# Mixture-of-experts results scatter-added into a residual copy in DRAM, in place of slot stores and gathers

## The diff under test

The routing weights times half the gate are kept as a row of 16 per token, appended to the stored normed row, so that a gather brings them with it. VectorE picks from each gathered row the weight of the block's expert. ScalarE multiplies with it while it copies the result out of PSUM (the factor 0.5 is in the weight). The residual, with the shared expert in it, is written to a DRAM tensor x_d once before the blocks, and GpSimd adds each block's 128 rows to it with an indirect DMA that accumulates; rows of empty slots go to 128 spare rows. An accumulate is issued only when the one before it has landed, and four gathers are issued ahead of the first. After the first mixture x_d is read back into xres, after the second it is copied to the output. The token list holds numbers one higher than before, so that an empty slot can be told from token 0; two lists are made from it.

```diff
+        "dump": p[:, None] + NTOK + 1,
...
-        xg = [sb(f"xg{i}", [P, H]) for i in range(2)]
+        xg = [sb(f"xg{i}", [P, H + E]) for i in range(2)]
...
@@ sync
+                sp.dma_start(hd[m].rearrange("(i p) h -> p i h", p=P)[:, :, H:H + E], cw[:, :, :]).then_inc(q("cw_st"), 16)
...
-                def store(b):
-                    sp.wait_ge(q("ob_rdy"), b.n + 2)
-                    sp.dma_start(yd[m][bass.ds(b.n * P, P), :], ob[b.par][:, :]).then_inc(q(f"ob_st{b.par}"), 16)
+                def residual():
+                    sp.wait_ge(q("sh_x"), NT * mo.shared)
+                    sp.dma_start(xd[m][0:NTOK, :].rearrange("(i p) h -> p i h", p=P), xres[:, :, :]).then_inc(q("xd_st"), 16)
+                    sp.dma_start(xd[m][NTOK:NTOK + P, :], xres[:, 0, :]).then_inc(q("xd_st"), 16)
+                def scattered():
+                    for par in range(2):
+                        sp.wait_ge(q(f"ob_st{par}"), 16 * (mo.NB // 2 + 1 - par))
...
             mixture(0)
+            for i in range(NT):
+                sp.dma_start(xres[:, i, :], xd[0][i * P:(i + 1) * P, :]).then_inc(s[f"x2_in{i // 2}"], 16)
             mixture(1)
-            for i in range(NT):
-                sp.wait_ge(s["f1_yg_used"], MOES[1].K * (i + 1))
-                sp.dma_start(out[i * P:(i + 1) * P, :], xres[:, i, :]).then_inc(s["out_done"], 16)
+            for i in range(4):
+                rows = slice(i * 2 * P, (i + 1) * 2 * P)
+                sp.dma_start(out[rows, :], xd[1][rows, :]).then_inc(s["out_done"], 16)
...
@@ vector, experts
+                def weight(b, first=False):
+                    v.wait_ge(q(f"xg_in{b.par}"), 16 * (b.h + 1))
+                    v.tensor_tensor(wpick[b.par][:, :], xg[b.par][:, H:H + E],
+                                    ecmp[:, bass.ds(b.n, 1), :].rearrange("p x e -> p (x e)"), ALU.mult).then_inc(s["dchain"], 1)
+                    v.wait_ge(s["dchain"], base + (1 if first else 2 * b.n))
+                    v.tensor_reduce(wslot[b.slot][:, :], wpick[b.par][:, :], AX.X, ALU.add).then_inc(q("ws_rdy"), 1)
...
-            def combine(m):
-                v.wait_ge(q("sh_x"), NT * mo.shared)
-                for n in range(NT * mo.K):
-                    i, k = n // mo.K, n % mo.K
-                    v.wait_ge(q(f"yg_in{n % NYG}"), 16 * (n // NYG + 1))
-                    if k > 0:
-                        v.wait_ge(q("yg_used"), n)
-                    ins = v.scalar_tensor_tensor(xres[:, i, :], yrow[n % NYG][:, :], wk[:, i, k:k + 1], xres[:, i, :],
-                                                 ALU.mult, ALU.add)
-                    ins.then_inc(q("yg_used"), 1)
-                    if m == 0 and k == mo.K - 1:
-                        v.wait_ge(q("yg_used"), n + 1)
-                        tile_stats(i)
+            def combined():
+                for i in range(NT):
+                    v.wait_ge(s[f"x2_in{i // 2}"], 32)
+                    tile_stats(i)
...
@@ gpsimd, gathers
-                for b in range(mo.NB):
+                def gather(b):
                     g.wait_ge(q("xt_mm"), b + 1)
+                    if b >= 2:
+                        g.wait_ge(q("ws_rdy"), b - 1)
                     g.indirect_dma_start(out=xg[b % 2][:, :], out_offset=None, in_=hd[m],
                                          in_offset=bass.IndirectOffsetOnAxis(ap=tli[:, b:b + 1], axis=0)).then_inc(q(f"xg_in{b % 2}"), 16)
-                for par in range(2):
-                    g.wait_ge(q(f"ob_st{par}"), 16 * (mo.NB // 2 + 2 - par))
-                for n in range(NT * mo.K):
-                    if n >= NYG:
-                        g.wait_ge(q("yg_used"), n - NYG + 1)
-                    g.indirect_dma_start(out=yrow[n % NYG][:, :], out_offset=None, in_=yd[m],
-                                         in_offset=bass.IndirectOffsetOnAxis(ap=sloti[:, n:n + 1], axis=0)).then_inc(q(f"yg_in{n % NYG}"), 16)
+                def scatter(b):
+                    g.wait_ge(q("ob_rdy"), b + 2)
+                    if b == 0:
+                        g.wait_ge(q("xd_st"), 32)
+                    else:
+                        g.wait_ge(q(f"ob_st{(b - 1) % 2}"), 16 * ((b - 1) // 2 + 1))
+                        g.sem_inc(q("ob_free"), 1)
+                    g.indirect_dma_start(out=xd[m], out_offset=bass.IndirectOffsetOnAxis(ap=tls[:, b:b + 1], axis=0),
+                                         in_=ob[b % 2][:, :], in_offset=None, compute_op=ALU.add).then_inc(q(f"ob_st{b % 2}"), 16)
+                for b in range(NB + 4):
+                    if b < NB:
+                        gather(b)
+                    if b >= 4:
+                        scatter(b - 4)
...
@@ scalar, mixture
                 def out_(b):
                     c.wait_ge(q("o_mm"), b.n + 5)
-                    c.wait_ge(q(f"ob_st{b.par}"), 16 * (b.h + 1))
-                    c.mul(ob[b.par][:, :], bank[5][:, :], 0.5).then_inc(q("ob_rdy"), 1)
+                    c.wait_ge(q("ob_free"), b.n + 1)
+                    c.wait_ge(q("ws_rdy"), b.n + 1)
+                    c.activation(ob[b.par][:, :], bank[5][:, :], ACT.Copy, scale=wslot[b.slot][:, 0:1]).then_inc(q("ob_rdy"), 1)
```

More of the change, by code:

```diff
@@ L76, in constants @@
         "iota": np.broadcast_to(p[None, :], (P, P)),
-        "prow": p[:, None],
+        "prow": p[:, None] + 1,
+        "dump": p[:, None] + NTOK + 1,
         "tri": np.broadcast_to((np.arange(E)[None, :] < np.arange(E)[:, None]).reshape(1, E * E), (P, E * E)),
@@ L194, in build @@
         lgT = ob
-        NYG = 6
-        yrow = [hidT[:, i // 2, (i % 2) * H:(i % 2 + 1) * H] for i in range(NYG)]
         NBM = MOES[0].NB
@@ L225, in build @@
         wk = sb("wk", [P, NT, KM])
+        cw = sb("cw", [P, NT, E])
+        wpick = [sb(f"wpick{i}", [P, E]) for i in range(2)]
+        wslot = [sb(f"wslot{i}", [P, 1]) for i in range(4)]
         ecmp = sb("ecmp", [P, NBM, E])
@@ L232, in build @@
         tlf = sb("tlf", [P, NBM])
+        tlraw = sb("tlraw", [P, NBM])
+        tlempty = sb("tlempty", [P, NBM])
+        ebc = sb("ebc", [P, NBM])
         tli = sb("tli", [P, NBM], I32)
+        tls = sb("tls", [P, NBM], I32)
         halfg = sb("halfg", [P, 4])
-        hd = [nc.dram_tensor(f"hid_d{m}", [NTOK, H], F32).ap() for m in range(2)]
-        yd = [nc.dram_tensor(f"y_d{m}", [mo.NB * P, H], F32).ap() for m, mo in enumerate(MOES)]
+        hd = [nc.dram_tensor(f"hid_d{m}", [NTOK, H + E], F32).ap() for m in range(2)]
+        xd = [nc.dram_tensor(f"x_d{m}", [NTOK + P, H], F32).ap() for m in range(2)]
         amask = sb("amask", [P, T])
@@ L267, in build @@
         qk_rdy v_rdy as_mm  smx_rdy am_rdy aexp_rdy at_mm aT_rdy ao_mm ao_used attb_mm att_x exp_in""".split()
+        names += [f"x2_in{i}" for i in range(4)]
         for mo in MOES:
@@ L270, in build @@
             list_rdy eb_rdy w_in0 w_in1 w_in2 w_in3 xg_in0 xg_in1 xt_mm xt_rdy h_mm th_rdy  z_rdy zt_mm zt_rdy o_mm ob_rdy ob_st0 ob_st1
-            sw_in sh_mm sh_th sh_z sh_zt sh_ztr sh_o sh_x yg_in0 yg_in1 yg_in2 yg_in3 yg_in4 yg_in5 yg_used""".split()]
+            sw_in sh_mm sh_th sh_z sh_zt sh_ztr sh_o sh_x cw_rdy cw_st xd_st ob_free ws_rdy""".split()]
         s = {n: sem(n) for n in names}
@@ L325, in mixture @@
                     sp.wait_ge(s["hid_rdy"], (2 * m + 1) * NT + i + 1)
-                    sp.dma_start(hd[m][i * P:(i + 1) * P, :], hid[:, i, :]).then_inc(q("hid_st"), 16)
+                    sp.dma_start(hd[m][i * P:(i + 1) * P, 0:H], hid[:, i, :]).then_inc(q("hid_st"), 16)
+                sp.wait_ge(q("cw_rdy"), 1)
+                sp.dma_start(hd[m].rearrange("(i p) h -> p i h", p=P)[:, :, H:H + E], cw[:, :, :]).then_inc(q("cw_st"), 16)
                 sp.wait_ge(q("eb_rdy"), 1)
@@ L352, in mixture @@
                     sp.wait_ge(q("sh_o"), NT * mo.shared)
-                step(Turn(0, 0))
+                residual()
+                weights(Turn(0, 3))
                 with sp.Fori(0, (mo.NB - 7) // 4) as j:
                     for c_ in range(1, 5):
-                        step(Turn(j, c_))
-                for n in range(mo.NB - 6, mo.NB):
-                    step(Turn(0, n), more=n + 3 < mo.NB)
+                        weights(Turn(j, c_).next(3))
+                for n in range(mo.NB - 6, mo.NB - 3):
+                    weights(Turn(0, n + 3))
+                scattered()
             mixture(0)
+            for i in range(NT):
+                sp.dma_start(xres[:, i, :], xd[0][i * P:(i + 1) * P, :]).then_inc(s[f"x2_in{i // 2}"], 16)
             mixture(1)
-            for i in range(NT):
-                sp.wait_ge(s["f1_yg_used"], MOES[1].K * (i + 1))
-                sp.dma_start(out[i * P:(i + 1) * P, :], xres[:, i, :]).then_inc(s["out_done"], 16)
-            sp.wait_ge(s["out_done"], 16 * NT)
+            for i in range(4):
+                rows = slice(i * 2 * P, (i + 1) * 2 * P)
+                sp.dma_start(out[rows, :], xd[1][rows, :]).then_inc(s["out_done"], 16)
```

(76 more changed lines are left out.)

## What the kernel has to compute

```python
x = x + jnp.tanh(g_xattn[0]) * _L0_xattn_ref(...)
x = x + jnp.tanh(g_ffn[0]) * _L0_ffn_ref(_layernorm(x), ...)   # 16 experts, inner 256, top 4
x = x + jnp.tanh(g_xattn[1]) * _L1_xattn_ref(...)
x = x + jnp.tanh(g_ffn[1]) * _L1_ffn_ref(_layernorm(x), ...)   # 16 experts, inner 128, top 2

# _L0_ffn_ref (the second differs in softmax scores, sizes and no bias)
scores = jax.nn.sigmoid(x @ gate_w.T) + bias
topk_w, topk_idx = jax.lax.top_k(scores, TOPK)
topk_w = topk_w / (jnp.sum(topk_w, axis=-1, keepdims=True) + 1e-20)
cw = jnp.sum(jax.nn.one_hot(topk_idx, E) * topk_w[..., None], axis=1)
z = jax.nn.silu(jnp.einsum('th,eih->eti', x, Wg)) * jnp.einsum('th,eih->eti', x, Wu)
out = jnp.einsum('eti,ehi->th', z * cw.T[:, :, None], Wd)
out = out + jax.nn.silu(x @ Sg.T) * (x @ Su.T) @ Sd.T
```

## The kernel as it stood

| | us |
|---|---|
| median of 3 runs | 1491.43 |
| lowest and highest | 1485.96, 1492.88 |
| span of the profiled execution | 1490.8 |

### One profiled run, no edit

One profiled execution on the slowest core, in us unless ns is written; L12 is line 12 of the kernel. 1 busy time (PEld: TensorE's weight loads), 2 busy tenths in 40 slices (PEclk: granted clock), 3 DMA queues, 4 the chain that ended last, 5 costly groups with the idle time before them and its releaser, 6 DMA issues.

```text
span 1490.8 us, 36942 instructions
## 1 busy us (share of the span) xinstructions
PE 1221.2 (82%) x14073; PEld 831.7 (56%) x14073; DVE 635.6 (43%) x2239; ACT 362.5 (24%) x1255; POOL 227.6 (15%) x424
## 2 busy tenths in 40 slices
PE   2899999999999999988789999996067768988881
PEld 1588888888888888833344444442033333455550
DVE  3544444444444444444612222222658866431223
ACT  2122222222222222201022222221057730013330
POOL 0000000000000000000411111112733301012214
PEclk9755555555555555559989999998579989999995
DMA  8000000000000000012179999995600030029986
GB/s 209 5 0 0 0 0 0 0 0 0 0 0 0 0 0 0 0 42 79 69 273 353 356 340 369 346 355 203 184 3 0 0 141 22 36 93 318 307 295 191
DMA packets 64255, 171.04 MB, mean 115 GB/s; under 512 B 8293, under 2 KB 24485, under 8 KB 57574
## 3 DMA queue, kind: packets, MB, share of 16 engines
q1 hardware_dynamic: 54150, 137.70, 25.8%
q0 software_dynamic: 10080, 33.04, 7.8%
HBM read 143.94 MB, written 26.77 MB: 115 GB/s over the span
## 4 chain that ended last, share of the span: by engine, by line
PE 62%; DVE 12%; DMA 11%; issue 4%; ACT 4%; POOL 3%; SPq 3%; DVEq 0%; POOLq 0%; ACTq 0%
PE bank L1185 10%; PE bank L1058 8%; DMA region<-in_w 7%; PE bank L1199 5%; PE bank L1083 4%; PE bank L1125 4%; PE bank L1038 4%; PE bank L1064 4%; PE bank L1075 3%; PE bank L1036 3%; PE bank L1142 3%; POOL hidT L818 3%; PE bank L1052 2%; PE bank L1067 2%; PE bank L1061 2%
## 5 line engine op out<-in xcount | busy, mean ns | idle before, releaser
L1185 PE MATMUL bank<-region,xgT 128*128 128x512 f32 (+1 forms) x624 | 233.7, 518 | 21.6 <-DMA region<-in_w 21.0
L1185 PEld LDWEIGHTS bank<-region,xgT 128*128 128x128 f32 x624 | 113.5, 192 | 102.0 <-issue 83.1
L1036 PE MATMUL bank<-al,region 128*128 128x16 f16 x2080 | 124.9, 175 | 17.2 <-DVE al L506 17.2
L671 DVE SCALAR_TENSOR_TENSOR ga<-gth,bank 128x256 f32<-128x256 f32 (+1 forms) x78 | 28.7, 368 | 257.9 <-ACT gth L931 257.9
L1058 PE MATMUL bank<-va,th 128*16 128x2 f32 x4096 | 119.5, 166 | 21.0 <-ACT th L888 21.0
L1058 PEld LDWEIGHTS bank<-va,th 128*16 128x16 f32 x4096 | 114.0, 103 | 38.0 <-ACT th L888 38.0
L811 POOL DMA_INDIRECT xg<-hid_d,tli x78 | 74.3, 952 | 385.8 <-PE bank L1178 353.2
L1036 PEld LDWEIGHTS bank<-al,region 128*128 128x128 f16 x2080 | 108.7, 104 | 38.1 <-DVE al L506 35.7
L1199 PE MATMUL bank<-region,zT 128*128 128x512 f32 x250 | 121.9, 600 | 0.9 <-DVE zT L678 0.9
L1038 PE MATMUL bank<-al,region 128*128 128x16 f16 x2080 | 114.4, 174 | 0.0
L1038 PEld LDWEIGHTS bank<-al,region 128*128 128x128 f16 x2080 | 106.1, 104 | 0.0
(11 more groups left out here) (211 smaller groups left out, 1900.9 us busy)
## 6 DMA issues: line engine op xcount, KB each, us to landing
region<-in_w SPq DMA_DIRECT2D x47, 1024.0 KB, 6.7
region<-in_w SPq DMA_DIRECT2D x78, 512.0 KB, 8.0
y_d<-ob SPq DMA_DIRECT2D x78, 256.0 KB, 5.6
region<-in_w SPq DMA_DIRECT2D x31, 256.0 KB, 6.6
hid_d<-hid SPq DMA_DIRECT2D x16, 256.0 KB, 3.7
region<-in_s SPq DMA_DIRECT2D x3, 1024.0 KB, 4.9
xres<-in_x SPq DMA_DIRECT2D x8, 256.0 KB, 4.1
region<-comb_d SPq DMA_DIRECT2D x2, 1024.0 KB, 13.3
```

The source lines that it names most:

```text
L1036: ins = t.matmul(dst, toep[:, w], al2[:, 0, :], start=(u in FIRST), stop=False)
L1185: ins = t.matmul(bank[2 + b.par][:, 0:2 * I], xgT[b.par][:, c, :], wbuf1[b.slot][:, c, 0:2 * I], start=(c == 0), stop=(c == HC - 1))
```

## A guess before measuring

A serial chain of scatter-add landings was taken to bound both expert stages: 1491 - 49 (combines) + 2 (small additions) + 57 + 76 (first and second stage) = 1577 us, range 1470 to 1690 us.

## Measured

Run time went up by 6.7%.

The changed kernel takes 1588.39 us (median of 4 runs, 1583.06 to 1596.92) against 1489.76 us for the kernel before in the same comparison: a ratio of 1.0674, with a 95% interval of 1.0635 to 1.0713. It is slower by about 99 us.

What follows compares the result with a forecast made beforehand.

Steps and rivals of the forecast that it cites:

- The main step of the forecast: Both expert stages: each scatter-add waits until the one before has landed, so a block can't take less than one landing.
- 7.2 and 6.5 us on a block: Estimated landing of one scatter-add in the first and second expert stage, against 6.7 and 6.2 us for a gather.
- +57: First expert stage: 47 blocks x 7.2 us + 10 of filling = 348 us, against 291 before.
- +76: Second expert stage: 31 blocks x 6.5 us + 8 = 210 us, against 134 before.
- What gave back: Combines of 53 and 31 us after the expert stages removed, less what replaces them: 34 + 15 = 49 us saved.
- what is left behind each stage: Last scatter-add plus 2 MB reload with statistics, about 19 us; after the second stage, last scatter-add plus DRAM copy, about 16.
- The other side of the forecast: Accumulate lands in about 4.5 us; first stage keeps pace, second loses some 14 us; about 1458 us; chance of faster 0.19.

## Review

### Why the prediction was right, and where a term was off

1577 us was forecast, with a range of 1470 to 1690 us, and 1588.39 us measured.

The kernel is slower because its scatter-adds form a serial chain that is longer than the work it has to hide behind: the two expert stages take 135 us more, and the smaller combines give back only 38. The main step of the forecast was this chain: every scatter-add waits for the landing of the one before, so that a block can't be shorter than one landing. That was right and is the main cause. In the changed kernel the scatter-adds follow one another every 7.39 us in the first stage and 6.47 us in the second, and in 74 of 76 intervals the next is issued within 1.6 us of the last packet of the one before. With two target tensors in turn, and so no wait for the scatter-add just before, the kernel with the same accumulates took 1478.51 us, 110 us less; with four output buffers, which that kernel had too, and the chain kept it took 1596.58 us.

The forecast put 7.2 and 6.5 us on a block as one landing, an estimate above the 6.7 and 6.2 us of a gather. The periods fit to 0.2 us, but their parts were not as told. The landing took 6.5 us in the first stage and 5.6 us in the second in the mean, less than a gather there by the medians (6.2 against 7.3 and 5.0 against 5.2 us), and some 0.8 us more passed between the landing and the next issue, a term that the forecast put at nothing. The landing was estimated too long and this term was left out, and the two cancelled. So did the stages: the first cost 66.9 us for +57, as some 18 us lay outside the 46 periods where 10 were put, and the second 68.4 us for +76, as 30 periods and 7 us came where 31 and 8 us were put. Together that is 135 us where 133 were forecast. The mechanism was right; that the sum came so close is in part luck.

What gave back was overstated. 34 and 15 us were forecast for the two combines and 30.7 and 7.6 us came, 38 in place of 49. The term that was mis-sized is what is left behind each stage, the last scatter-add with a reload or a copy: 19 and 16 us were put, 22.3 and 23.8 us came. The forecast let one scatter-add stand there; in fact a backlog of the chain does. The last down product of the second stage ended at 1564.6 us, three scatter-adds were then still to land, and the copy to the output began only at 1579.05 us, as the timeline of the kernel after shows:

```profile
1563.30 1.55 POOL L843 DMA_INDIRECT x_d<-ob,tls  x1 [4.11 <-DMA x_d<-ob,tls]
...
1568.88 1.55 POOL L843 DMA_INDIRECT x_d<-ob,tls  x1 [4.03 <-ACT ob L968]
1574.52 1.55 POOL L843 DMA_INDIRECT x_d<-ob,tls  x1 [4.09 <-issue]
1579.05 2.52 SPq L377 DMA_DIRECT2D out<-x_d  x4
```

With two targets in turn, where a scatter-add doesn't wait for the one just before, the same two stretches took 16.5 and 16.0 us.

The other side of the forecast was an accumulate that lands in 4.5 us, like the quickest gather, and lets the kernel come out at 1458 us. The row it leaned on has 3.5 us for the quickest gather, not 4.5. The quickest scatter-adds did land in 4.4 to 4.6 us, but the mean under load was 6.5 and 5.6 us, and even on a DMA with nothing else to do, where they landed in 4.5 to 4.7 us, the period was 5.3 us. That shorter links give time back was sound all the same: with scatters that overwrite instead of adding, in the same chain, the kernel took 1503.88 us, 85 us less than changed; with such scatters and two targets in turn it took 1440.54 us, 3% under the kernel before; with two targets, the additions kept and four buffers for gathered rows it took 1453.09 us, 2.3% under it. So the serial accumulate takes away more than the removal of the combines gives. These times are bounds and not finished kernels: the kernels with two targets leave out the sums of the odd blocks, those with overwriting scatters all sums, and what adding two targets up would cost is not measured.

The forecast said nothing of where the wait would show. It showed as 126.5 us in which TensorE waited for gathered rows, because GpSimd issues each gather right behind a scatter-add. Doubling the buffers for gathered rows turned them into 7.0 us, and 100.3 us of waiting for the output appeared; the kernel gained 19 us only. In the second stage these buffers matter once the chain is loosened: with two targets they took that stage from 174.4 to 143.9 us and the kernel from 1478.51 to 1453.09 us.

On why the chain is in the kernel at all, the Trainium skill, "DMA: Bandwidth & Descriptors", Rules for kernel authors, says that an accumulating DMA reads its destination and writes it later, so that another accumulate of the same bytes has to wait for its semaphore. No run here shows an addition lost; the kernels with two targets keep that rule for each target.

### What to carry to other kernels

When transfers have to follow one another, the price of one is its whole time from issue to the next issue, here 5.3 us on an idle DMA and 6.5 to 7.4 us on a loaded one, for 256 KB; compare that with the length of the step that it has to hide behind, before counting what is saved elsewhere. A second target, used in turn, took most of it away, before the price of adding the two up. And when an in-order engine issues both the chained transfer and the one that the next step needs, the chain shows up as a wait for the latter: follow the issuing engine's timeline before adding buffers.

### What the runs showed of the hardware

- A scatter with an addition is not a plain scatter with a little more: its instruction took 1.59 against 0.99 us on GpSimd, it moved 2 KB packets where the plain one moved 4 KB packets, and its quickest landing was 4.4 against 2.7 us. Whether the addition or the finer packets cost more, no run here parts.
- Of the 5.3 us period on an idle DMA, only 2.1 us lay between the first and the last packet; 2.1 us passed before the first and 1.1 us after the last. The Trainium skill, "DMA: Bandwidth & Descriptors", Anatomy of one DMA, gives a fixed part of about 2.0 us and says that most of it is the wait for the receipt of the write; the trace shows about 1.1 us behind the last packet, 0.35 us of it until the landing is told, and 2.1 us ahead of the first, of which 1.56 us are GpSimd's instruction. The part that can be seen behind the last packet is thus the smaller one here; whether the packets' own times hold some of the receipt, the trace doesn't tell.
- TensorE's granted clock, as a mean over the second stage, fell from 0.97 (108.73 of 134 us busy) to 0.82 (129.21 of 205 us busy), and its up products took 474 ns there in the mean, against 396 ns. It was at 0.82 with two targets too (124.39 of 174 us busy) and back at 0.97 with plain scatters and two targets (105.58 of 132 us busy). In the changed kernel it goes with the waiting and sets no period, since 29 of 30 intervals ended with a landing. In the kernel with two targets, whose second stage doesn't run at the pace of the landings, the same matmuls kept TensorE busy for 19 us more than at 0.97, and there it may be part of the cost.
